# Criss-cross attention on one core: probabilities applied on half of the array's rows, sums added two tiles at a time

## The edit

Each line's probabilities are applied on its own 64 partitions: a product takes 64 rows of the values and the 64 columns of its line, so that a tile takes 24 products of 64 columns. The zero blocks of `pt` are no longer read. Products of the two lines alternate. The sums of two successive tiles share two banks, one for each line, and VectorE adds them with one instruction for each line: two adjacent rows, or two adjacent columns, at a time. The number of additions and their 512 elements stay the same. TensorE waits for, and VectorE is released by, pairs of tiles.

```diff
+        def out_bank(i, a):
+            return ps[:, OUT_BANKS[(i - i % 2) % OUTS + a], :]
+
+        def out_of(i, a, c):
+            first = 128 * c + 64 * (i % 2) if i < COL_FROM else 256 * (i % 2) + 64 * c
+            return out_bank(i, a)[:, first:first + 64]
...
-        def sums_and_place(m, kind, t, sums):
-            if kind == "row":
-                return sums.rearrange("p (c n) -> p c n", n=W), x_rows(m, t, 1)
-            return sums.rearrange("p (a n) -> p a n", a=2), ap(xs[m][:, 0, 0, t:t + 1], [(HALF, 2), (W, CH * H)])
...
                         if i >= OUTS:
-                            pe.wait_ge(added, b * TILES + i - OUTS + 1)
-                        elif i == 1:
+                            if i % 2 == 0:
+                                pe.wait_ge(added, b * TILES + i - OUTS + 2)
+                        elif i == 0:
                             pe.wait_ge(pt_out, b * len(APPLY) + 2)
-                        elif i in (4, 5):
-                            pe.wait_ge(v_lo, b * HALF + HALF - 5 + i)
+                        elif i == 4:
+                            pe.wait_ge(v_lo, b * HALF + HALF)
...
                         for c in range(CH):
-                            if kind == "row":
-                                dst = ps[:, OUT_BANKS[i % OUTS], P * c:P * c + P]
-                            else:
-                                dst = ap(ps[:, OUT_BANKS[i % OUTS], 64 * c:64 * c + 1], [(256, 2), (1, 64)])
-                            v_high_part, v_low_part = (v[:, c, P * part:P * part + P] for part in range(2))
-                            p_high, p_low = (pt[:, g % 2, part, k] for part in range(2))
-                            pe.matmul(dst, v_high_part, p_high, start=True, stop=False)
-                            pe.matmul(dst, v_high_part, p_low, start=False, stop=False)
-                            last = pe.matmul(dst, v_low_part, p_high, start=False, stop=True)
+                            for p_part, v_part in ((0, 0), (1, 0), (0, 1)):
+                                for a in range(2):
+                                    line = slice(64 * a, 64 * a + 64)
+                                    dst = out_of(i, a, c)
+                                    last = pe.matmul(dst, v[line, c, P * v_part:P * v_part + P],
+                                                     pt[line, g % 2, p_part, k, line],
+                                                     start=(p_part == 0 and v_part == 0), stop=(v_part == 1))
                         last.then_inc(out_mm, 1)
...
-                for g, (kind, n) in enumerate(APPLY):
-                    for k in range(SET):
-                        t, i = SET * n + k, SET * g + k
-                        if i == COL_FROM:
-                            dve.wait_ge(added, b * TILES + i)
-                        dve.wait_ge(out_mm, b * TILES + i + 1)
-                        bank = ps[:, OUT_BANKS[i % OUTS], :]
-                        sums, place = sums_and_place(m, kind, t, bank)
+                for i in range(0, TILES, 2):
+                    t = i % HALF
+                    if i == COL_FROM:
+                        dve.wait_ge(added, b * TILES + COL_FROM)
+                    dve.wait_ge(out_mm, b * TILES + i + 2)
+                    for a in range(2):
+                        if i < COL_FROM:
+                            place = ap(xs[m][:, 0, HALF * a + t, :], [(H * W, CH), (1, 2 * W)])
+                        else:
+                            place = ap(xs[m][:, 0, 0, HALF * a + t:HALF * a + t + 1], [(W, CH * H), (1, 2)])
+                        sums = ap(out_bank(i, a), [(128, CH), (1, 2 * W)] if i < COL_FROM else [(1, 256), (256, 2)])
                         dve.scalar_tensor_tensor(out=place, in0=sums, scalar=out_mul[:, 0:1], in1=place,
                                                  op0=ALU.mult, op1=ALU.add).then_inc(added, 1)
```

## What the kernel has to compute

```python
B, C, H, W = (16, 512, 64, 64); CQ = C // 8
q = einsum('bchw,oc->bohw', x, Wq) + bq        # 64 channels
k = einsum('bchw,oc->bohw', x, Wk) + bk        # 64 channels
v = einsum('bchw,oc->bohw', x, Wv) + bv        # 512 channels
e_h = einsum('bchw,bcgw->bhwg', q, k)          # scores along the column, own pixel masked
e_w = einsum('bchw,bchu->bhwu', q, k)          # scores along the row
att = softmax(concat([e_h, e_w], 3), 3)
out_h = einsum('bcgw,bhwg->bchw', v, att[..., :64])
out_w = einsum('bchu,bhwu->bchw', v, att[..., 64:])
return gamma[0] * (out_h + out_w) + x
```

## Baseline

| what | before |
|---|---|
| time, median of 3 runs | 3653.71 us (3648.12 to 3655.49) |
| span of the profiled execution (its own time is not among the data) | 3663.9 us |
| TensorE (PE) busy | 3140.0 us, 86% |
| VectorE (DVE) busy | 2543.0 us, 69% |
| ScalarE (ACT) busy | 1953.5 us, 53% |
| GpSimd (POOL) busy | 1412.0 us, 39% |
| VectorE's additions, line 765 | 974.6 us, 1024 of 1037 ns |
| TensorE waiting in line 522 for the ring of columns (matmuls) | 181.7 us |
| mean granted TensorE clock | 0.953 of full speed |

### One profiled run, no edit

How to read it: one execution, slowest core, us unless ns; L and a number is a source line. 1 busy time by engine, 2 the same in 40 slices (tenths; PEclk the granted TensorE clock), 3 DMA queues, 4 the chain that set the end, 5 groups by cost and what they waited for, 6 DMA issues and landing times.

```text
span 3663.9 us, 68033 instructions
## 1 busy us (share of the span) xinstructions
PE 3140.0 (86%) x24064; PEld 2694.8 (74%) x24064; DVE 2543.0 (69%) x2648; ACT 1953.5 (53%) x3347; POOL 1412.0 (39%) x903
## 2 busy tenths in 40 slices
PE   6988879898897988989889798897978989789895
PEld 5777767777777777777778777787777877768775
DVE  5586675966759667596775957669577685776856
ACT  4645546455564545655456554564535646356462
POOL 4434344343344333443334433444324444243441
PEclk9999999999999999999989999999999999899998
DMA  4383653927539275392744827457283563835636
GB/s 141 82 255 100 167 182 87 275 76 183 176 84 287 63 187 169 94 281 63 205 144 117 258 70 212 135 135 234 75 234 112 151 212 81 235 105 154 209 81 196
DMA packets 514383, 577.70 MB, mean 158 GB/s; under 512 B 37344, under 2 KB 431072, under 8 KB 514016
## 3 DMA queue, kind: packets, MB, share of 16 engines
q1 hardware_dynamic: 493536, 539.36, 51.1%
q10 hardware_dynamic: 20480, 33.57, 3.4%
HBM read 270.80 MB, written 268.44 MB: 147 GB/s over the span
## 4 chain that ended last, share of the span: by engine, by line
PE 61%; DVE 12%; issue 11%; DMA 5%; ACT 4%; POOL 4%; ACTq 2%; SPq 1%; DVEq 0%; POOLq 0%
PE ps L419 14%; PE ps L421 14%; PE ps L420 14%; DVE xs L765 7%; PE ps L473 6%; PE ps L474 5%; DMA v_ring<-v_dram 5%; POOL split_lo L317 3%; PE ps L522 3%; PE ps L524 3%; PE ps L523 3%; ACT split_hi L544 2%; ACTq L551 1%; DVE split_lo L317 1%; DVE more_lo L317 1%
## 5 line engine op out<-in xcount | busy, mean ns | idle before, releaser
L317 POOL TENSOR_TENSOR split_lo<-xs,split_hi 128x1024 fp32r<-128x1024 f32 x288 | 744.5, 2587 | 1235.1 <-ACT split_hi L544 966.2
L765 DVE SCALAR_TENSOR_TENSOR xs<-ps,out_mul,xs 128x512 f32<-128x512 f32 x1024 | 974.6, 1037 | 104.3 <-PE ps L524 104.1
L419 PE MATMUL ps<-wv_hi,split_hi 128*128 128x512 f32 x2048 | 830.7, 406 | 103.1 <-POOL split_lo L317 103.1
L711 DVE SCALAR_TENSOR_TENSOR v_rows<-ps,v_mul,v_rows 128x512 f16<-128x512 f32 x512 | 376.6, 748 | 725.6 <-ACT v_rows L603 723.7
L421 PE MATMUL ps<-wv_hi,split_lo 128*128 128x512 f32 x2048 | 827.7, 404 | 0.0
L420 PE MATMUL ps<-wv_lo,split_hi 128*128 128x512 f32 x2048 | 825.2, 403 | 0.0
L603 ACT ACTIVATE v_rows<-ps,v_mul 128x512 f16<-128x512 f32 x512 | 346.5, 683 | 543.2 <-PE ps L421 542.0
L544 ACT ACTIVATE split_hi<-xs 128x1024 fp32r<-128x1024 f32 x368 | 385.7, 1052 | 390.4 <-PE ps L421 298.4
L522 PE MATMUL ps<-pt,v_ring 128*128 128x128 f16 x2048 | 391.6, 232 | 200.6 <-DMA v_ring<-v_dram 181.7
L419 PEld LDWEIGHTS ps<-wv_hi,split_hi 128*128 128x128 f32 x2048 | 397.5, 194 | 210.7 <-issue 104.9
L420 PEld LDWEIGHTS ps<-wv_lo,split_hi 128*128 128x128 f32 x2048 | 396.7, 194 | 95.9
(11 more groups left out here) (90 smaller groups left out, 5952.3 us busy)
## 6 DMA issues: line engine op xcount, KB each, us to landing
xs<-x_dram SPq DMA_DIRECT2D x256, 512.0 KB, 8.9
v_dram<-v_rows SPq DMA_DIRECT2D x1024, 128.0 KB, 2.4
v_ring<-v_dram SPq DMA_DIRECT2D x512, 256.0 KB, 6.4
out_dram<-xs SPq DMA_DIRECT2D x256, 512.0 KB, 6.7
k_high<-k_high ACTq DMA_DIRECT2D x128, 128.0 KB, 4.2
k_low<-k_low ACTq DMA_DIRECT2D x128, 128.0 KB, 4.3
wv_t_sb<-wv_t_dram SPq DMA_DIRECT2D x1, 1024.0 KB, 6.4
wv_sb<-wv_dram SPq DMA_DIRECT2D x1, 1024.0 KB, 9.2
```

The costliest lines, as they stand in the source:

```text
L317: eng.tensor_tensor(by_row(slot("lo", s)), x_tiles(m, rows_of(s)), by_row(slot("hi", s)).bitcast(F32), ALU.subtract).then_inc(lo_split_poo ...
L419: pe.matmul(dst, lh, rh, start=(c == 0), stop=False)
L711: dve.scalar_tensor_tensor(out=v_tile(m, t)[:, :, P:2 * P], in0=v_bank(t), scalar=v_mul[:, 0:1], in1=v_tile(m, t)[:, :, 0:P], op0=ALU.mult ...
L765: dve.scalar_tensor_tensor(out=place, in0=sums, scalar=out_mul[:, 0:1], in1=place, op0=ALU.mult, op1=ALU.add).then_inc(added, 1)
```

## On the chip

The kernel now needs 2.6% more time.

| what | before | after |
|---|---|---|
| median | 3652.98 us (3648.12 to 3655.49, 4 runs) | 3750.21 us (3743.05 to 3756.26, 4 runs) |
| ratio, 95% interval | | 1.0259 (1.0237 to 1.0282) |
| span of the profiled execution | 3663.9 us | 3745.0 us (its own time 3747.37 us) |
| mean granted TensorE clock | 0.953 | 0.89 |

The kernel became 2.6% slower, and the time lies above the forecast range. These are lines of the page after: busy times, the DMA queues, and the groups of the additions (line 770 now) and of the products (line 524 now). Behind a group's count stand its busy time in us, the mean ns of one, and the engine's idle time before it with what ended it.

What follows compares the result with a forecast made beforehand. The prediction took VectorE's column additions as the bound, then the ring's refills at 22 us. A gain of 6 us per image, 16 x 6 = 96 us, off the time before gave 3560 us, range 3490 to 3690.

Steps and rivals of the forecast that it cites:

- If they cost half as much each, or two lines overlap, nothing is lost: TensorE's 24 products of half the columns: at half the cost each, or with overlap, a tile stays at 0.67 us or falls.
- The way to the other side: TensorE's products: no line overlap, each weight load 0.055 us, 1.33 us a tile, about 3940 us in all; slower had chance 0.20.
- The additions: VectorE in the column tiles: adjacent pairs in `xs` bring one addition to 0.7 to 0.95 us instead of 1.25.
- The row additions: VectorE in the row tiles: no gain, since an addition of 512 elements still costs 0.66 us.
- Six us an image from shorter additions, 96 us in all: Column tiles: the last 24 take some 20 us by VectorE instead of 30, refills then limit; 16 x 6 = 96 us gained.
- the next limit: Ring refills in the column tiles: 12 places of 0.52 MB at about 0.29 MB per us, 22 us, become the limit.

## Afterwards

### Why the prediction was wrong

**The main cause: TensorE waits for its own instructions.** Twice the products are twice the matmuls and weight loads, and these arrive in packets of about 256 through the DMA engines, which in this stage are full of loads. In the stage that applies the probabilities TensorE's pauses rose from 15.3 to 32.0 us an image, and those that no engine and no tracked transfer ended from 1.7 to 19.8 us. Of the 68 of these over 1.5 us, 66 ended 1.2 to 1.8 us after an instruction packet had landed. The last product moved from 63.6 to 70.0 us after the first one, and the first product of the next image came 5.0 us later. From image to image that is 5.8 us; over the 15 steps, less 5.2 us gained in the last image, it makes about the 81 us by which the two traces differ (the medians differ by 97).

Three comparisons show that neither the work on half rows nor the pairs are the cause. With the sums by pairs but the 12 full products kept, the kernel took 3642.73 us against 3662.31 us of the kernel before (0.9944). With 12 of the 24 half-row products left, it took 3633.77 us (0.9918), at an even lower clock in that stage. And with the next image's loads moved out of the stage and most bytes of the ring's refills left out, the last of the 24 products ended at 50.7 us instead of 70.0, with all of the half-row work still there.

**"If they cost half as much each, or two lines overlap, nothing is lost": the step that failed.** Its condition came true, and more: at the full clock 126 half-row products fit into 1.9 us, 0.015 us each, so that 24 of them are 0.36 us where 12 full ones took 0.67. The conclusion, that nothing is lost, did not follow, because it priced a product by the array's time alone and put the fetching of its instructions at nothing. What the runs showed in its place are 18.1 us more an image of pauses that no engine and no tracked transfer ended, nearly all of the long ones just after an instruction packet. Those packets were already in the page as the queue q8 (214 packets, 3.51 MB), beside windows of this stage with a DMA share of 1.0, and nobody asked who else needed those engines.

**The way to the other side was named with the wrong mechanism.** The prediction's slow case let each weight load keep its 0.055 us, 1.33 us a tile and 3940 us in all. In the trace the weight loads and products of the two lines overlap (126 of each in 1.9 us) and are not the limit; the tile is slow for want of instructions, and the loss, 97 us, is a third of the forecast 287. That "slower" had a chance of 0.20 was for a reason that did not occur.

**The additions: right.** The estimate was 0.7 to 0.95 us for a column addition in adjacent pairs; measured were 0.73 us in the series of eight and a median of 0.70 from start to start in all images, where it had been 1.24. The row additions gained nothing, as forecast. The Trainium skill, in the page "Vector Engine (DVE) Microarchitecture Reference" under the SBUF access granule, says that a port streams at its full rate only while its elements come in runs of at least two adjacent 4-byte words that begin on an 8-byte boundary. The trace agrees: the pairs took 0.70 us where single words a line apart had taken 1.24. The hop in PSUM with every element, which that section does not measure, cost little here: 0.70 us from start to start, against 0.66 us for rows read without a hop.

**Six us an image from shorter additions, 96 us in all: mis-sized.** With the sums by pairs alone the kernel gained 20 us (3662.31 to 3642.73), 1.2 us an image. The refill of the ring, the buffer through which the columns' values come back from DRAM, was named as the next limit but sized at 22 us by one window of 299 GB/s; the refills run at about 243 GB/s, 6.3 MB / 0.243 MB per us = 26 us, behind a wait in which the next image's loads come first. And, with the transfers in place, the next image follows TensorE's last product, not the last addition: with the sums by pairs alone that product ended at 64.2 us as against 63.6, and the next image's first product started at 66.4 as against 66.6, although the additions were done 3.5 us sooner. Two images are one turn of the program's loop. Within a turn TensorE went on to the second image at once with the shorter additions, and 0.8 us after its last product before the change. At the end of a turn it paused in every kernel that keeps the transfers (5.5 us before, 3.5 us after, 4.9 us with the sums by pairs alone) until 1.6 to 2.0 us after an instruction packet had landed, and there the earlier additions gained nothing: the next image's first product came at 70.3 us with and without them. With most bytes of the refills left out besides, TensorE's end came 10.5 us earlier and the kernel took 3497.36 us against 3655.31: with the shorter additions it was the ring that set TensorE's pace. What the refills alone would have given was not run.

What stays open: without the transfers, pauses put down to "issue" remained, 11.6 us an image, most of them still ending just after a packet. Whether they are the fetch's own duration or come from how early it is asked for, no run here tells. That TensorE's instructions are 64 bytes long and that q8 is its queue is read from the counts (24,576 instructions more, which would fill 96 packets, and 88 packets more) and from the pauses that end with its landings, not from a label. Whether 24 half-row products beat 12 full ones where the DMA engines are quiet was not run either.

### What to carry to other kernels

Before splitting a product into more and smaller ones, count the instructions per us that the engine will need, and look at the DMA share of that stage: in this kernel instructions came through the same engines as the loads, some 256 at a time, and pauses put down to "issue" at even counts of instructions, each ending just after a packet of the instruction queue, were the sign. The end of a loop's turn is another place to look for them. Here the split lost where the DMA engines were full, although each engine's busy time fell. And when an engine's work is halved, check that what paces the next stage is that engine, and price the transfer that comes next by its sustained rate.

### What the runs showed of the hardware that was not expected

- Products on alternating halves of the rows overlap beyond the stream of their columns: 126 of 64 columns in a window of 1.9 us at clock 1.00 (0.015 us each), and 118 in 3.2 us at clock 0.50 (0.027 us each), each with its own weight load of 128 columns. A full product of 128 columns started every 0.055 us. The starts come in twos, one on each half of the rows: 0.003 to 0.004 us apart at the full clock, and the next two 0.029 us after them. The Trainium skill, "TensorE: Matmul & The Clock Gate", in its section "Wait — 56ns, not 53.3ns?", gives a floor of about 25 ns from start to start. On one half of the rows the trace agrees, with 0.029 us; for products that alternate between the halves it measured less, 0.015 us on average.

```profile
1134.60:1137.80 3.20, 3.20 (x118) 3.13 (x118) 2.42 (x4) 0.00 (x0) 0.00 (x0) 0.50 1.08 238
1152.80:1154.70 1.90, 1.90 (x126) 1.85 (x126) 1.39 (x3) 0.59 (x2) 1.16 (x1) 1.00 0.87 248
```

- A lower clock need not cost: the run with half of the half-row products paused most in the stage and had a granted clock of 0.55 there, against 0.93 in the kernel before, and was faster.
- An instruction packet of 16 KB moved in about 1.1 us, but in the changed kernel, with the DMA engines full, the next one landed only every 6 us or so in the stage (about 4 us with the transfers taken out), and TensorE went on 1.2 to 1.8 us after the landing.
